# One core: s of the first 1024 rows spread by way of HBM instead of by eight turns on TensorE, exp for c in SBUF, and new banks for turned tiles and D

### What is the reference?

```
def _L0_gnn_ref(x, adj, W, a1, a2):       # N = 4096 rows, 256 features
    h = x @ W.T
    src = h @ a1
    dst = h @ a2
    e = leaky_relu(src[:, None] + dst[None, :], negative_slope=0.2)
    e = where(adj == 0, -9e15, e)
    attention = softmax(e, axis=1)
    return attention @ h
h = maximum(layernorm(x), 0)
return x + _L0_gnn_ref(h, adj, W, a1, a2)
```

### Which lines change?

s of the first eight tiles is no longer turned on TensorE. After the edge loads of the first four tiles, SyncE waits until tile 7 of `h_sb` is kept, stores the column of s (1024 numbers of 4 bytes, each written by itself) to a buffer `s_flat` in HBM, waits for the store, and loads it back onto all 128 partitions of `c_row`. ScalarE's four `exp_c` steps read `c_row` in SBUF and write over it, where they read PSUM before. The two PSUM banks that held the turned s are free: turned tiles of x rotate over four banks and not three, and the two PSUM regions used to find the largest d get banks that no turned tile uses, so that `turn_d` waits no more for a split of VectorE. The order of all other steps on each engine stays as it was.

```
--- before.py
+++ after.py
@@ -55,8 +55,6 @@
     SOON = T - LATE
     BUSY_START, BUSY_SUMS = 1, 1
     XB = 4
-    CT = 512 // P
-    CW = CT * P
     PARTS = {0: ((0, 2), (2, 4), (4, 6), (6, 8)), 1: ((0, 4), (4, 8))}
     LOW_PARTS = {0: ((0, 4), (4, 8)), 1: ((0, 4), (4, 8))}
 
@@ -166,12 +164,12 @@
         row_sum = sb("row_sum", [P, 1])
         row_inv = sb("row_inv", [P, 2])
         c_flat = nc.dram_tensor("c_flat", [T, P], fp32, kind="Internal").ap()
+        s_flat = nc.dram_tensor("s_flat", [RB, P], fp32, kind="Internal").ap()
         ps = ctx.enter_context(nc.psum_tensor("ps", [P, 8, 512], fp32))
-        bank_w, bank_n, bank_d, bank_s = 4, 1, 0, 4
+        bank_w, bank_n, bank_d, bank_e = 4, 1, 4, 5
         bank_h = 6
-        banks_t = (2, 3, 1)
+        banks_t = (2, 3, 1, 0)
         TB = len(banks_t)
-        LAST_IN_BANK_D_TURNED = max(t for t in range(T) if t % TB == TB - 1)
         a_rows_turned = ps[:, bank_h + 1, 0:2 * KC]
         a_turned = a_rows_turned.rearrange("p (n c) -> p n c", c=KC)
         a_cols = ident_a[:].rearrange("p (c n) -> p c n", n=2)[:, 0:P // 2 + 2:P // 2 + 1, :]
@@ -236,7 +234,8 @@
         d_safe_ready = sem("d_safe_ready")
         c_exp_ready = sem("c_exp_ready")
         c_col_ready = sem("c_col_ready")
-        s_spread = sem("s_spread")
+        s_stored = sem("s_stored")
+        s_loaded = sem("s_loaded")
         gp_ready = sem("gp_ready")
         v_lo_ready = sem("v_lo_ready")
         v_ones_ready = sem("v_ones_ready")
@@ -332,10 +331,17 @@
 
             def load_tiles(g, q, first):
                 for u in range(U):
-                    if u >= R or not first:
-                        sp.wait_ge(weights_ready, g * T + q * U + (u - R + 1))
+                    if first and u < R:
+                        continue
+                    sp.wait_ge(weights_ready, g * T + q * U + (u - R + 1))
                     load_edges(u, q * U + u, g)
 
+            for u in range(R):
+                load_edges(u, u, 0)
+            sp.wait_ge(*kept(RB - 1))
+            sp.dma_start(s_flat.rearrange("t p -> p t"), h_sb[:, 0:RB, F], allow_slow_non_contiguous=True).then_inc(s_stored, 16)
+            sp.wait_ge(s_stored, 16)
+            sp.dma_start(c_row[:, 0:WG], s_flat.rearrange("t p -> (t p)").partition_broadcast(P)).then_inc(s_loaded, 16)
             load_tiles(0, 0, True)
 
             def load_c(g):
@@ -483,10 +489,9 @@
 
             def exp_c(m):
                 k0, k1 = PARTS[0][m]
-                bank, column = bank_s + k0 // CT, k0 % CT * P
                 act.wait_ge(c_bias_ready, 1)
-                act.wait_ge(s_spread, k0 // CT + 1)
-                nc.scalar.activation(c_row[:, k0 * P:k1 * P], ps[:, bank, column:column + (k1 - k0) * P], ACT.Exp,
+                act.wait_ge(s_loaded, 16)
+                nc.scalar.activation(c_row[:, k0 * P:k1 * P], c_row[:, k0 * P:k1 * P], ACT.Exp,
                                      bias=exp_bias[:, 0:1], scale=exp_scale[:, 0:1]).then_inc(c_exp_ready, 1)
 
             def hi_part(t, m):
@@ -932,7 +937,7 @@
             dve.wait_ge(d_all_spread, 1)
             nc.vector.tensor_reduce(d_top[:], ps[:, bank_d, 0:LATE * P], AX.X, ALU.max).then_inc(d_top_ready, 1)
             dve.wait_ge(d_turned, 1)
-            nc.vector.tensor_reduce(d_early[:], ps[:, banks_t[-1], 0:P], AX.X, ALU.max).then_inc(d_early_ready, 1)
+            nc.vector.tensor_reduce(d_early[:], ps[:, bank_e, 0:P], AX.X, ALU.max).then_inc(d_early_ready, 1)
             dve.wait_ge(d_top_ready, 1)
             dve.wait_ge(d_early_ready, 1)
             nc.vector.tensor_scalar(d_safe[:], d_top[:], d_early[:, 0:1], D_MARGIN, ALU.max, ALU.add).then_inc(d_safe_ready, 1)
@@ -1236,13 +1241,6 @@
                                             start=False, stop=(c == KC - 1))
                 last.then_inc(h_done, 1)
 
-            def turn_s(t):
-                pe.wait_ge(*kept(t))
-                last = nc.tensor.transpose(ps[:, bank_s + t // CT, t % CT * P:(t % CT + 1) * P],
-                                           h_sb[:, t, F:F + 1].to_broadcast([P, P]), ident[:])
-                if t % CT == CT - 1:
-                    last.then_inc(s_spread, 1)
-
             def spread_d():
                 pe.wait_ge(w2_ready, 1)
                 pe.wait_ge(hnt_hi_ready, T)
@@ -1254,8 +1252,7 @@
 
             def turn_d():
                 pe.wait_ge(d_part_ready, 1)
-                pe.wait_ge(hnt_lo_ready, LAST_IN_BANK_D_TURNED + 1)
-                nc.tensor.transpose(ps[:, banks_t[-1], 0:P], d_up[:, 0:1].to_broadcast([P, P]), ident[:]).then_inc(d_turned, 1)
+                nc.tensor.transpose(ps[:, bank_e, 0:P], d_up[:, 0:1].to_broadcast([P, P]), ident[:]).then_inc(d_turned, 1)
 
             keep_busy(bank_h, 3)
             turn(0)
@@ -1266,7 +1263,6 @@
             project_hi(1)
             project_w_lo(1)
             turn(2)
-            turn_s(0)
             project_lo(1)
             turn(3)
             project_hi(2)
@@ -1276,8 +1272,6 @@
             project_w_lo(3)
             project_lo(3)
             turn(4)
-            turn_s(1)
-            turn_s(2)
             turn(5)
             turn(6)
             project_hi(4)
@@ -1298,7 +1292,6 @@
             turn(10)
             project_hi(8)
             project_w_lo(8)
-            turn_s(3)
             turn(11)
             project_lo(8)
             project_hi(9)
@@ -1386,16 +1379,12 @@
             project_hi(29)
             project_w_lo(29)
             project_lo(29)
-            turn_s(4)
-            turn_s(5)
             project_hi(30)
             project_w_lo(30)
             project_lo(30)
             project_hi(31)
             project_w_lo(31)
             project_lo(31)
-            turn_s(6)
-            turn_s(7)
             def product(u, t, k, part, v, start, stop):
                 width = F if v else FD
                 return nc.tensor.matmul(ps[:, k, 0:width], part[:, u % R, k * P:(k + 1) * P],
```

More of the change, by code:

```diff
@@ L1237, in project_lo @@
                 last.then_inc(h_done, 1)
[L1239 to L1244, removed]
             def spread_d():
```

### What does the profiler show before the change?

One profiled execution on the slowest core, in us unless ns is written; L12 is line 12 of the kernel. 1 busy time (PEld: TensorE's weight loads), 2 busy tenths in 40 slices (PEclk: granted clock), 3 DMA queues, 4 the chain that ended last, 5 costly groups with the idle time before them and its releaser, 6 DMA issues.

```text
span 383.1 us, 9232 instructions
## 1 busy us (share of the span) xinstructions
PE 376.6 (98%) x3366; PEld 331.1 (86%) x3366; DVE 364.0 (95%) x458; ACT 195.0 (51%) x271; POOL 42.0 (11%) x66
## 2 busy tenths in 40 slices
PE   8999899999999999999999999999999999999996
PEld 6788688888888888888888888888888888888885
DVE  5999999999999999999999999999987999999965
ACT  5899754744443644344445544444446443444330
POOL 3887020000000001110000002100000011100000
PEclk9999999999999999999999999999999999999999
DMA  7910476847676666766666667766665567766503
GB/s 241 373 74 2 130 226 223 265 169 244 219 228 216 202 220 216 246 224 221 216 223 211 212 210 233 240 221 219 220 203 186 172 214 243 224 226 217 172 2 110
DMA packets 25840, 77.69 MB, mean 203 GB/s; under 512 B 2900, under 2 KB 8280, under 8 KB 25816
## 3 DMA queue, kind: packets, MB, share of 16 engines
q1 hardware_dynamic: 24528, 74.20, 59.8%
q0 software_dynamic: 1280, 3.16, 2.2%
q10 hardware_dynamic: 8, 0.00, 0.0%
HBM read 73.14 MB, written 4.21 MB: 202 GB/s over the span
## 4 chain that ended last, share of the span: by engine, by line
PE 96%; DVE 2%; ACT 1%; issue 1%; POOL 0%; ACTq 0%; POOLq 0%
PE ps L1401 87%; PE ps L1235 2%; PE ps L1224 2%; PE ps L1209 2%; PE ps L1230 2%; PE ps L1190 1%; DVE rows_sb L1114 0%; PE ps L1180 0%; PE ps L1174 0%; ACT p_hi L499 0%; DVE stats L720 0%; ACT h_sb L462 0%; ACT L615 0%; DVE w_lo L813 0%; DVE hnt_lo L739 0%
## 5 line engine op out<-in xcount | busy, mean ns | idle before, releaser
L1401 PE MATMUL ps<-v_sb,p_hi 128*128 (+2 forms) x2048 | 251.8, 273 | 1.5 <-ACT p_hi L499 1.4
L509 ACT ACTIVATE p_hi<-p_sb,gp 128x1024 f16<-128x1024 f32 x126 | 144.4, 1149 | 166.5 <-DVE p_sb L780 139.9
L1401 PEld LDWEIGHTS ps<-v_sb,p_hi 128*128 128x128 f16 x2048 | 199.6, 98 | 27.4 <-issue 1.7
L787 DVE SCALAR_TENSOR_TENSOR p_lo<-p_sb,gp,p_hi 128x1024 f16<-128x1024 f32 x126 | 160.3, 1273 | 7.2 <-ACT p_hi L509 6.6
L780 DVE SCALAR_TENSOR_TENSOR p_sb<-c_row,gp,adj_sb 128x1024 f32<-128x1024 uint32 (+1 forms) x126 | 160.0, 1274 | 0.0
L1401 PE MATMUL ps<-v_sb,p_lo 128*128 (+1 forms) x1024 | 142.7, 273 | 0.0
L1401 PEld LDWEIGHTS ps<-v_sb,p_lo 128*128 128x128 f16 x1024 | 100.0, 98 | 12.6 <-DVE p_lo L787 0.2
L446 POOL DMA_DIRECT2D out<-rows_sb x24 | 13.0, 541 | 263.0 <-DVE rows_sb L1081 262.9
L395 POOL TENSOR_SCALAR hn_sb<-x_sb,moments,rstd 128x256 f32<-128x256 f32 x17 | 21.3, 1260 | 4.0 <-DVE rstd L729 4.0
L739 DVE SCALAR_TENSOR_TENSOR hnt_lo<-ps,hnt_hi 128x256 f16<-128x256 f32 x32 | 12.9, 409 | 0.2 <-ACT hnt_hi L478 0.2
L462 ACT ACTIVATE h_sb<-ps 128x258 f32<-128x258 f32 x32 | 12.4, 389 | 1.1 <-PE ps L1235 1.1
(11 more groups left out here) (87 smaller groups left out, 89.8 us busy)
## 6 DMA issues: line engine op xcount, KB each, us to landing
adj_sb<-adj_t SPq DMA_DIRECT2D x128, 512.0 KB, 4.8
x_sb<-x SPq DMA_DIRECT2D x7, 512.0 KB, 8.9
out<-rows_sb POOLq DMA_DIRECT2D x24, 128.0 KB, 4.6
c_row<-c_flat SPq DMA_DIRECT2D x3, 512.0 KB, 6.5
out<-rows_sb SPq DMA_DIRECT2D x8, 128.0 KB, 1.7
x_sb<-x SPq DMA_DIRECT2D x2, 256.0 KB, 3.7
w_nat<-w SPq DMA_DIRECT2D x1, 256.0 KB, 2.9
c_flat<-c_blocks POOLq DMA_DIRECT2D x4, 4.0 KB, 2.7
```

The costliest lines, as they stand in the source:

```text
L509: nc.scalar.activation(p_hi[:, u % R, :], p_sb[:, u % R, :], ACT.Copy, scale=p_scale[:, bass.ds(t, 1)])\
L787: nc.vector.scalar_tensor_tensor(out=p_lo[:, u % R, :], in0=p_sb[:, u % R, :], scalar=p_scale[:, bass.ds(t, 1)], in1=p_hi[:, u % R, :], op ...
L1401: return nc.tensor.matmul(ps[:, k, 0:width], part[:, u % R, k * P:(k + 1) * P], v_sb[:, bass.ds(t, 1), v, 0:width], start=start, stop=stop ...
```

### How long did it take before?

| what | value |
|---|---|
| median of 3 runs | 385.02 us (384.99 to 385.13) |
| span of the profiled execution | 383.1 us |
| PE busy | 376.6 us (98%) |
| DVE busy | 364.0 us (95%) |
| ACT busy | 195.0 us (51%) |
| POOL busy | 42.0 us (11%) |
| PE in the chain that ended last | 96% |
| share of that chain on the products (L1401) | 87% |
| granted TensorE clock | 1.00 in every stretch |
| DMA share from 0 to 10, 10 to 20, 20 to 30, 30 to 40 us | 0.76, 1.08, 0.10, 0.00 |
| the 8 turns of s (L1241) | 275 ns each from start to modelled end; a pair holds 0.22 us of the chain |

### What happened to the run time?

The kernel needs nearly the same time, 0.14% less.

The changed kernel takes 384.55 us (median of 21 runs), the kernel before 385.15 us in the runs beside it. The ratio is 0.9986, 95% interval 0.998 to 0.9992: faster by 0.14%, some 0.54 us (the two medians lie 0.60 us apart), and so within the 0.2% that were called no change.

The account below looks back on a forecast made before the run. The start of TensorE's dense stage bounds the gain: VectorE's idle 0.36 us plus 0.15 us of margin at the third tile, about 0.5 us, giving 384.5 us, range 383.7 to 385.3.

Parts of the forecast that it names:

- Dense from 43 us on, so only the start counts: From about 43 us to the end TensorE hardly idles; the gain is what brings that stage's start forward.
- The turns' own time is worth nothing: Eight removed turns on TensorE, some 0.11 us each, count as nothing, since they stand where TensorE waits anyway.
- a 0.21 us wait of TensorE for GpSimd: Early four turns: TensorE already waits 0.21 us for a tile GpSimd normalised, so the last turned tiles come no earlier.
- VectorE gains only its idle 0.36 us: Hand-over: exp_c moves up 0.73 us, VectorE only 0.36 us, as its four weight parts run back to back for 2.17 us.
- Then 0.15 us of margin limits the third tile: Third tile: high part ends at 47.23 us, TensorE starts at 47.38; this 0.15 us was added to the gain.
- The way by HBM is hidden: Tile 7 kept near 17 us, load of 512 KB takes 6.5 us: s there near 30 us, exp_c starts at 38.
- The feared case: Store of 1024 single numbers takes over 15 us, exp_c waits for the load: about 387 us; slower had chance 0.13.
- Banks: Four banks for turned tiles change little, as TensorE doesn't wait for a bank there.

### Why the prediction came true, and which of its steps did not hold

**The main cause.** The 0.54 us (ratio 0.9986) are one wait. Before, ScalarE's third exp for c stood idle 0.73 us until TensorE had turned the last two tiles of s, behind all its projections; the high parts, VectorE's weights and TensorE's first products queued up behind that exp. With s in SBUF since about 32 us the wait is gone, and the stretch from the product that finds the last d to the first product of the third tile shortened from 11.70 to 11.06 us. Putting back this wait, with the four turns it is for, in the changed kernel made the stretch 11.83 us and the time 1.0005 of the kernel before; the turns without the wait cost nothing there (11.06 us, 0.9986). Taking it out of the kernel before, by moving two turns up by a few steps and with nothing going by HBM, made it 11.00 us and the time 0.9985.

**Dense from 43 us on, so only the start counts: held.** From the first product of the third tile to VectorE's last reduction, near 380 us, it took 333.26 to 333.28 us in all seven traces. What was won ahead of it was neither given back nor added to.

**The turns' own time is worth nothing: held for the places where they stood, but not as a rule.** With all eight turns put back into the changed kernel and nobody waiting for them, the ratio stayed at 0.9986. The late ones fall before waits for ScalarE (0.21 us and 0.44 us were left behind them). The early ones cost nothing where they stood: without them and with three banks, the trace kept a constant 0.25 to 0.26 us behind that of the kernel before from 8.4 us to 36 us. Put back a few steps later, they cost some 0.1 us of a trace. But four turns moved together to the place behind the turn of tile 12 cost 0.44 us: VectorE then waited 0.48 us for a turned tile and passed the delay on to GpSimd. The reason given for the early turns, a 0.21 us wait of TensorE for GpSimd near 35 us, was too broad, as they stood between 10.6 and 17.8 us: a wait late in a stage says nothing of the slack at every place ahead of it.

**VectorE gains only its idle 0.36 us: failed.** The prediction took a group of four weight parts, 2.17 us long, to run without a wait. It did not. From the start of the first part to the end of the fifth, VectorE took 41.97 - 38.95 = 3.02 us before and 2.36 us after, a gain of 0.66 us. Of this, 0.36 us is the idle time that had a bracket of its own. Another 0.14 us is idle time inside the grouped line: the third exp ended at 40.04 + 0.56 = 40.60 us, and the fourth part started at 40.64 us (with the wait put back into the changed kernel, the same idle time was 0.17 us and had a bracket). The rest, some 0.15 us, is overlap: two parts in a row that wait for nobody start 0.40 us apart though each takes 0.48 us, and a wait between them loses that as well, twice here. A line with a count gives the time from its first start to its last end, and small waits inside it are not told.

**Then 0.15 us of margin limits the third tile: failed, and cancelled part of the error.** The prediction took the 0.15 us from the end of the third tile's high part to TensorE's first product on it for time in hand, and added it: 0.36 + 0.15 = 0.5 us. It is no time in hand. After the change the high part ended at 45.87 + 1.15 = 47.02 us and TensorE started on it at 47.16 us, again 0.14 to 0.15 us later, and so it was in all seven traces. The first product of all, before which TensorE stood idle for 1.20 us, also started 0.15 us after the end of its high part (40.50 + 0.50 = 41.00 us, and 41.15 us). So it is a delay of the hand-over, in which TensorE stands idle: by single records its last product before the third tile started 0.27 us ahead of the next, where products in a row start 0.11 us apart. The third tile thus waits for VectorE's weights and ScalarE's high part. The bound was VectorE's true gain: counted from the product that finds the last d, its fifth part ended 0.62 us earlier than before, and the third tile started 0.64 us earlier. In the kernel before with two turns moved up it was 0.68 and 0.70 us. The first products gained more, the full 0.73 us (40.84 - 36.10 = 4.74 us from that product, for 41.15 - 35.68 = 5.47 us), and lost 0.09 us of it again by the third tile. The time predicted, 0.5 us less, lies near the 0.54 us measured with one term too small and another that did not apply: that is in part luck.

**The way by HBM is hidden: held, with less room than said.** Tile 7 was kept at about 18.6 us, not 17 (18.2 us in the kernel before), the store kept SyncE waiting 9.1 us, and s was on all partitions near 32 us, not 30; exp began at 38.34 us. The feared case, a store of over 15 us, would have used up these 6 us. Its price of 387 us was off: by the prediction's own terms a store of 15 us ends the load at 17 + 15 + 6.5 = 38.5 us, half a us late, which gives about 385.5 us. The Trainium skill, page "DMA: Bandwidth & Descriptors", section "Rules for kernel authors", has it that a transfer whose last dimension is not contiguous becomes one descriptor per element; the trace agrees, with 1056 more packets under 512 B than before (3956 for 2900) for 1024 numbers.

**Banks: held.** With three banks for turned tiles in place of four the changed kernel took the same time, 0.9985 of the kernel before. The new banks for the largest d brought nothing either: the turn of the early d started 0.87 us after the product that finds the last d both before and after (36.55 - 35.68 and 36.97 - 36.10 us).

What stays open is 0.1 us. From the product that finds the last d to the third tile, the changed kernel with the wait put back took 11.83 us and the kernel before 11.70 us; without the wait, the three kernels whose exps read SBUF took 11.05 to 11.06 us and the two whose exps read PSUM 10.99 and 11.00 us. The exps take 0.589 against 0.564 us each by the medians, which would give most of it, but exps from SBUF were not tried by themselves.

### What carries over to other kernels?

Ask first which of the removed instructions somebody waits for, and what order alone would do: here a detour by HBM, two banks and 16 fewer instruction records bought no more than moving two turns into an idle spot of TensorE bought (0.9986 and 0.9985). Measure a small gain between two marks of one trace, one ahead of the change and one behind it, since the start of a kernel can differ from run to run by more than the gain (the mark used here, the product that finds the last d, lay between 35.21 and 36.34 us in the seven traces, for a gain of 0.64 us). And do not put borrowed work in one lump into a stage where several engines feed each other in a ring: the four turns together behind the turn of tile 12 delayed the whole ring by 0.44 us, and the same four were free where TensorE was waiting for ScalarE.

### What did the runs show of the hardware that was not expected?

The store of 1024 numbers of 4 bytes to HBM, issued at 18.58 us, kept its issuer waiting 9.1 us. Part of that is the queue: edge loads were still moving until about 22 us. But its last packets ended before 22.9 us, and between 22.9 and 28 us no DMA packet of any kind is in the trace; the semaphore came only at 28.09 us. So over 5 us lie between the last packet and its completion. In the three variants of the changed kernel the wait was shorter, 7.6 to 7.9 us, and the time behind the last packet 3.5 to 4.5 us. The store of `c_flat`, as large and also to HBM but in runs of 128 bytes and from GpSimd's queue, took 2.7 us in all (median of four) before the change. The Trainium skill, "DMA: Bandwidth & Descriptors", section "Anatomy of one DMA — SWDGE (gpsimd) path", describes transfers from GpSimd's queue; it puts most of a fixed cost of about 2 us down to the receipt of the write and says that the delay can be surprisingly long for HBM. This store came from SyncE's queue; the direction agrees with its trace, and the size here, over 5 us, is larger. Whether the small writes or the queue make the difference was not tried.

The exp over 128x256 took a median of 0.589 us with its source in SBUF (written over by its result) and 0.564 us with its source in PSUM, four of each, 25 ns apart. The Trainium skill, "VectorE: DVE Perf Modes", section "The TRN2 errata — SBUF-src ops pay a fixed extra latency per instruction", gives ScalarE 224 cycles of fixed cost from SBUF and 172 from PSUM at 1.2 GHz, which would be 43 ns, an estimate; the sign agrees, and the measured 25 ns decides.

The start of the kernel moved from trace to trace for two reasons. TensorE's first turn waits for the load of the two small vectors a1 and a2, and started between 3.62 and 4.00 us. And TensorE's faster pace, 0.11 us and not 0.21 us from one product of 258 columns to the next, began between 5.1 and 10.7 us, also among kernels with the same code up to there (5.1, 7.9 and 9.4 us). With both, the product that finds the last d started anywhere from 35.21 to 36.34 us.
